# Attention with TensorE and VectorE step orders written out, and a latent stage in fp32

**Profiler page.** The page is one execution under the profiler, slowest core; times in us unless marked ns, Lnnn a source line. Parts: engine busy times, 40 slices in busy tenths (PEclk is TensorE's granted clock), DMA queues, the critical chain, the costliest instruction groups (busy, mean ns, idle before and its releaser), DMA issues. The chain is left out here.

```text
span 1764.1 us, 48101 instructions
## 1 busy us (share of the span) xinstructions
PE 1607.9 (91%) x19056; PEld 1014.7 (58%) x19056; DVE 1484.2 (84%) x3091; ACT 1226.4 (70%) x1683; POOL 1307.3 (74%) x912
## 2 busy tenths in 40 slices
PE   3999765999999999999999999999999999967999
PEld 2666531565666665666666665666666666644666
DVE  4888897999999999899999999989999998846763
ACT  3333251888888888888888888888888888863332
POOL 1445424888888888888888888888888887743545
PEclk9999985999999999999999999999999999988999
DMA  5333202111121112111121111111111112002334
GB/s 175 100 100 104 60 1 72 38 37 38 39 52 32 46 29 52 50 38 38 38 52 33 47 29 47 50 43 38 38 46 39 47 29 58 9 2 85 115 109 126
DMA packets 65341, 96.10 MB, mean 54 GB/s; under 512 B 11488, under 2 KB 23776, under 8 KB 64864
## 3 DMA queue, kind: packets, MB, share of 16 engines
q1 hardware_dynamic: 62320, 92.18, 19.1%
q10 hardware_dynamic: 2800, 0.85, 0.2%
HBM read 40.18 MB, written 2.36 MB: 24 GB/s over the span
## 5 line engine op out<-in xcount | busy, mean ns | idle before, releaser
L1233 POOL TENSOR_TENSOR area<-area 128x1024 f16<-128x1024 f32 (+1 forms) x512 | 831.2, 1645 | 168.1 <-ACT area L1196 168.0
L1121 DVE TENSOR_REDUCE area<-ps 128x1 f32<-128x512 f32 x1024 | 654.6, 685 | 66.6 <-PE ps L999 58.9
L1194 ACT ACTIVATE area<-ps 128x1024 f16<-128x1024 f32 x512 | 525.6, 1027 | 217.2 <-PE ps L1026 217.2
L1045 PE MATMUL ps<-cv_all,area 128*128 128x64 f16 x4096 | 458.2, 195 | 0.0
L1043 PE MATMUL ps<-cv_all,area 128*128 128x65 f16 x4096 | 456.5, 193 | 1.5 <-POOL area L1233 1.5
L1047 PE MATMUL ps<-cv_all,area 128*128 128x65 f16 x4096 | 454.9, 192 | 0.0
L999 PE MATMUL ps<-area 128*128 128x512 f16 x1024 | 395.9, 387 | 38.6 <-DVE area L1118 18.1
L1045 PEld LDWEIGHTS ps<-cv_all,area 128*128 128x128 f16 x4096 | 381.3, 97 | 82.2
L1043 PEld LDWEIGHTS ps<-cv_all,area 128*128 128x128 f16 x4096 | 384.8, 97 | 45.0 <-POOL area L1233 1.4
L1025 PE MATMUL ps<-area 128*128 128x512 f16 x1024 | 390.7, 382 | 5.9 <-DVE area L1145 1.7
L1026 PE MATMUL ps<-area 128*128 128x512 f16 x1024 | 389.0, 380 | 0.0
(11 more groups left out here) (160 smaller groups left out, 2277.0 us busy)
## 6 DMA issues: line engine op xcount, KB each, us to landing
area<-area SPq DMA_DIRECT2D x384, 128.0 KB, 2.7
area<-f_w_rows_in_dram SPq DMA_DIRECT2D x128, 256.0 KB, 3.3
xg<-in_x SPq DMA_DIRECT2D x4, 512.0 KB, 7.4
out_x<-xg SPq DMA_DIRECT2D x3, 512.0 KB, 4.5
area<-in_wup SPq DMA_DIRECT2D x1, 1024.0 KB, 8.0
cs<-in_rope SPq DMA_DIRECT2D x1, 1024.0 KB, 8.7
area<-area SPq DMA_DIRECT2D x64, 2.0 KB
area<-in_wo ACTq DMA_DIRECT2D x1, 512.0 KB, 6.7
```

Source lines behind the costliest of these rows:

```text
L1045: nc.tensor.matmul(o[:, 0:DH], p_hi[:, s % 4, c:c + P], latents[:, DH + 1:CV], start=False, stop=False, skip_group_check=True)
L1121: nc.vector.tensor_reduce(mx[:, hd, kh, qt:qt + 1], bank, AX.X, ALU.max).then_inc(s_mr, 1)
L1194: nc.scalar.activation(p_hi[:, s % 4, :], sc, ACT.Exp, scale=0.125).then_inc(s_e16, 1)
L1233: nc.gpsimd.tensor_tensor(p_lo[:, s % 4, c0:], src[:, (s // 2) % 2, :], p_hi[:, s % 4, c0:], ALU.subtract).then_inc(s_pp, 1)
```

**Old kernel.**

- median of three executions: 1767.47 us
- the profiled execution: time, span: 1765.87 us, 1764.1 us
- busy in the span: TensorE matmul, weight load: 1607.9 us (91%), 1014.7 us (58%)
- busy: VectorE, ScalarE, GpSimd: 1484.2 us (84%), 1226.4 us (70%), 1307.3 us (74%)

**Task.**

```python
x = x + 0.5 * ffn(layernorm(x))
x = x + attn(layernorm(x))
x = x + 0.5 * ffn(layernorm(x))

def attn(x):
    residual = x
    h = (x - mu) * rsqrt(var + LN_EPS) * ln_scale + ln_bias
    c_q, c_kv = h @ w_down_q.T, h @ w_down_kv.T
    q = (c_q @ w_up_q.T).reshape(b, s, H, DH).transpose(0, 2, 1, 3)
    k = (c_kv @ w_up_k.T).reshape(b, s, H, DH).transpose(0, 2, 1, 3)
    v = (c_kv @ w_up_v.T).reshape(b, s, H, DH).transpose(0, 2, 1, 3)
    q, k = rope(q), rope(k)
    attn = softmax(einsum('bhqd,bhkd->bhqk', q, k) / sqrt(DH))
    out = einsum('bhqk,bhkd->bhqd', attn, v)
    return out.transpose(0, 2, 1, 3).reshape(b, s, H * DH) @ w_out.T + residual
```

**Modification.** The items of a unit are put into 16 steps anew, and the place of each among the score halves (x, y) and the halves of the context product (p, q) is written out for TensorE; before, one fixed pattern of work and items in turn served all steps. VectorE gets an order of its own, in which L is the low half of the exponentials, S the inverse row sums, C the scaling of the context by them, and T and t the high and the low half of the transposed context. The scaling, one function before, is two. In the latent stage the activations and the down projections stay in fp32, one matmul for three, and the affine step goes from VectorE to ScalarE, whose cast goes away with GpSimd's subtraction. The fp32 weights are loaded twice side by side, which takes two more small transfers at the start, and their split into halves at the end of the first mixture is dropped.

```diff
-        wd2 = sb("wd2", [P, 2, 3, P], F16)
+        wdn = sb("w_down_twice", [P, 2, 2, DH])
...
-            act.dma_start(st_dn[:, 0:64], wdq).then_inc(s_small, 16)
-            act.dma_start(st_dn[:, 64:128], wdkv).then_inc(s_small, 16)
+            for r in range(2):
+                act.dma_start(wdn[:, 0, r, :], wdq).then_inc(s_small, 16)
+                act.dma_start(wdn[:, 1, r, :], wdkv).then_inc(s_small, 16)
...
                 for q in range(NQ + 1):
-                    some_norm(3)
+                    some_norm(6)
                     if q < NQ:
-                        v.wait_ge(s_yT, q + 1)
-                        if q >= 2:
-                            v.wait_ge(s_hlo, q - 1)
-                        nc.vector.tensor_scalar(h32[:, q % 2, :], ps[:, q % 2, :], lnsb[:, 0:1], lnsb[:, 1:2],
-                                                ALU.mult, ALU.add).then_inc(s_h32, 1)
-                        some_norm(3)
-
                         v.wait_ge(s_yn, q + 1)
                         for n in range(4 * q, 4 * q + 4):
                             nc.vector.tensor_scalar(xs[:, n, :], xs[:, n, :], rstd_1[:, TB + n:TB + n + 1], nmr[:, TB + n:TB + n + 1],
...
-
-            @block.gpsimd
-            def _(pool):
-                for q in range(NQ):
-                    pool.wait_ge(s_h32, q + 1)
-                    pool.wait_ge(s_hhi, q + 1)
-                    if q >= 2:
-                        pool.wait_ge(s_lat, 3 * (q - 1))
-                    nc.gpsimd.tensor_tensor(hh_lo[:, q % 2, :], h32[:, q % 2, :], hh_hi[:, q % 2, :],
-                                            ALU.subtract).then_inc(s_hlo, 1)
...
-                    act.wait_ge(s_h32, q + 1)
+                    act.wait_ge(s_yT, q + 1)
                     if q >= 2:
                         act.wait_ge(s_lat, 3 * (q - 1))
-                    nc.scalar.copy(hh_hi[:, q % 2, :], h32[:, q % 2, :]).then_inc(s_hhi, 1)
+                    nc.scalar.activation(h32[:, q % 2, :], ps[:, q % 2, :], ACT.Identity, scale=lnsb[:, 0:1],
+                                         bias=lnsb[:, 1:2]).then_inc(s_h32, 1)
...
-                    pe.wait_ge(s_hlo, q + 1)
+                    pe.wait_ge(s_h32, q + 1)
                     if q >= 2:
                         pe.wait_ge(s_llo, 3 * (q - 1))
-                    a_hi, a_lo = hh_hi[:, q % 2, :], hh_lo[:, q % 2, :]
                     for k in range(2):
-                        for m, (w_, a_) in enumerate(((0, a_hi), (0, a_lo), (1, a_hi))):
-                            last = nc.tensor.matmul(ps[:, bank + k, :], wd2[:, k, w_, :], a_, start=(m == 0), stop=(m == 2))
-                        last.then_inc(s_lat, 1)
+                        nc.tensor.matmul(ps[:, bank + k, :], wdn[:, k].rearrange("p r n -> p (r n)"), h32[:, q % 2, :],
+                                         start=True, stop=True).then_inc(s_lat, 1)
                     for j in range(4):
-                        cols = slice(P * j, P * j + P)
-                        for m, (a_, w_) in enumerate(((a_hi, 0), (a_hi, 1), (a_lo, 0))):
-                            last = nc.tensor.matmul(ps[:, bank + 2, DH * j:DH * j + DH], a_[:, cols], wd2[:, 1, w_, 0:DH],
-                                                    start=(j == 0 and m == 0), stop=(m == 2), skip_group_check=True)
+                        last = nc.tensor.matmul(ps[:, bank + 2, DH * j:DH * j + DH], h32[:, q % 2, P * j:P * j + P], wdn[:, 1, 0, :],
+                                                start=(j == 0), stop=True, skip_group_check=True)
                     last.then_inc(s_lat, 1)
 
...
-        plan = {s: [letters[c].pop(0) for c in step] for s, step in enumerate(
-            "aa aaaa Tm Tbb r rPb Pbb bbbb bb bbbb bcn cccc r rcc cc c".split())}
+        of_letter = {c: list(tiles_) for c, tiles_ in letters.items()}
+        pe_order = ("axapayq apxaqay xTpqym pTxqryb xybpq rpbxqy bxPbpyqbP xpbybq bxbybpq bxbypbq bxcybpq pxncqcy rxcypq pcrxyq cxcpqy xcpcqcy").split()
+        dve_order = ("aaaL aSCaa TtLm Ttrb bL rbS bPbLbPC bb bbb LbbSb bCcbL ncc rc LcrS cc LCccc").split()
+        plan = {s: [letters[c].pop(0) for c in step if c not in "xypq"] for s, step in enumerate(pe_order)}
...
                                 pe.wait_ge(s_e16, g + 1)
                                 pe.wait_ge(s_e32, g + 1)
-
-                            def even_half0(t=t, v_=v_, k_=k_):
-                                both_read()
-                                scores(v_, k_, t, 0)
-
-                            def even_half1(t=t, v_=v_, k_=k_):
-                                scores(v_, k_, t, 1).then_inc(s_s, 1)
-
-                            def odd_half1(t=t, v_=v_, k_=k_):
-                                both_read()
-                                scores(v_, k_, t, 1)
-
-                            def odd_half0(t=t, v_=v_, k_=k_, g=g):
-                                pe.wait_ge(s_pd, (g + 1) // 2)
-                                scores(v_, k_, t, 0).then_inc(s_s, 1)
-                            work += [odd_half1, odd_half0] if s % 2 else [even_half0, even_half1]
+                                scores(v_, k_, t, t % 2)
+
+                            def second_half(t=t, v_=v_, k_=k_, g=g):
+                                if t % 2:
+                                    pe.wait_ge(s_pd, (g + 1) // 2)
+                                scores(v_, k_, t, 1 - t % 2).then_inc(s_s, 1)
+                            work["x"], work["y"] = first_half, second_half
                         if g > 0:
                             u_, k_, s_ = (u, k, s - 1) if s > 0 else (u - 1, 1 - k, STEPS - 1)
-                            work += [lambda u_=u_, k_=k_, s_=s_: pv(u_, k_, s_, 0),
-                                     lambda u_=u_, k_=k_, s_=s_: pv(u_, k_, s_, 1).then_inc(s_pv, 1)]
+                            work["p"] = lambda u_=u_, k_=k_, s_=s_: pv(u_, k_, s_, 0)
+                            work["q"] = lambda u_=u_, k_=k_, s_=s_: pv(u_, k_, s_, 1).then_inc(s_pv, 1)
                         todo = items(s, left)
-                        todo = list(todo)
-                        for c in "wiwiwiwiii":
-                            if c == "i" and todo:
+                        for c in pe_order[s]:
+                            if c in work:
+                                work[c]()
+                            elif todo and todo[0] in of_letter.get(c, ()):
                                 misc(todo.pop(0), u, k, n, par, ot_read)
                                 n, par = n + 1, 1 - par
...
-                        both = bank.rearrange("p (t n) -> p t n", t=4)
-                        nc.vector.tensor_copy(cxt_hi[:, c_, :], both).then_inc(s_oh, 1)
-                        v.wait_ge(s_oh, u * 2 + (i + 1))
-                        nc.vector.tensor_tensor(cxt_lo[:, c_, :], both, cxt_hi[:, c_, :], ALU.subtract).then_inc(s_mr, 1)
+                        nc.vector.tensor_copy(cxt_hi[:, c_, :], bank.rearrange("p (t n) -> p t n", t=4)).then_inc(s_oh, 1)
                     else:
...
+                def context_low(item, u, par):
+
+                    i = item[3]
+                    c_ = slice(4 * i, 4 * i + 4)
+                    v.wait_ge(s_oh, u * 2 + (i + 1))
+                    nc.vector.tensor_tensor(cxt_lo[:, c_, :], ps[:, 6 + par, :].rearrange("p (t n) -> p t n", t=4), cxt_hi[:, c_, :],
+                                            ALU.subtract).then_inc(s_mr, 1)
 
...
                             nc.vector.tensor_tensor(r_lo[:, b_, :, h_], rc[:, c % 2], r_hi[:, b_, :, h_], ALU.subtract).then_inc(s_rl, 2)
 
-                def context(u, grp):
-
-                    hd, qh = grp // 2, grp % 2
+                def row_sums(u, grp):
+
                     o = ps[:, 4 + grp % 2, 0:4 * (DH + 1)].rearrange("p (t r) -> p t r", r=DH + 1)
                     v.wait_ge(s_pv, u * STEPS + (4 * grp + 4))
                     v.wait_ge(s_cx, u * 4 + (grp + 2))
                     nc.vector.reciprocal(rsum, o[:, :, DH]).then_inc(s_rs, 1)
+
+                def context(u, grp):
+
+                    hd, qh = grp // 2, grp % 2
+                    o = ps[:, 4 + grp % 2, 0:4 * (DH + 1)].rearrange("p (t r) -> p t r", r=DH + 1)
                     v.wait_ge(s_rs, u * 4 + (grp + 1))
                     nc.vector.tensor_tensor(cx[:, 4 * qh:4 * qh + 4, DH * hd:DH * hd + DH], o[:, :, 0:DH],
...
                     for s in range(STEPS):
                         todo = items(s, left)
-                        for m, item in enumerate(todo):
-                            misc(item, u, k, n, par)
-                            n, par = n + 1, 1 - par
-                            if s % 2 == 0 and m == min(1, len(todo) - 1):
-                                low(u * STEPS + (s + 1), s + 1)
-                        if s % 2 == 0 and not todo:
-                            low(u * STEPS + (s + 1), s + 1)
-                        if s % 4 == 0 and (u > 0 or s > 0):
```

(67 more changed lines are left out.)

**Estimate beforehand.** The prediction took TensorE to bound the attention at about 37 us per unit, VectorE close behind, and VectorE to bind the latent stage. It summed 1767 - 35 (attention) - 4 (latent stage) = 1728 us, range 1700 to 1768.

**Outcome.** Run time went down by 5.2%.

The kernel takes 1674.69 us against 1767.34 us (medians of four executions each), a ratio of 0.948 (95% interval 0.946 to 0.950): 92.7 us less.

A forecast was written before the change was run, and what follows sets the result against it.

The forecast's parts named there:

- The floor: In the attention, TensorE's work counted by matmul starts: about 37 us per unit, with VectorE close behind at 36.3 us.
- the share hidden: In the attention, 1.1 us of the 2.5 us of stalls per unit hidden; 32 units give 35 us.
- the spread of the max tiles: In the attention, at most three max tiles in a step instead of four; part of the 35 us, no own size.
- the places of score halves and products: In the attention, score halves and context products placed one by one between max tiles; part of the 35 us.
- the moved low halves: In the attention, three low halves moved to odd steps on VectorE; part of the 35 us, no own size.
- The scaling in two pieces: In the attention, splitting the context scale was said to hide only short semaphore gaps; no size given.
- The latent stage: The stage ahead of the attention, predicted to become 4 us shorter.
- The binding engine: In the latent stage, VectorE was said to bind: busy 9.62 of 10 us from 240 to 250.
- The affine step: In the latent stage, VectorE loses eight affine steps of 0.806 us, 6.4 us.
- GpSimd's subtraction: In the latent stage, it goes away; no gain was counted for it.
- the fp32 passes: In the latent stage, TensorE's fp32 passes were said to cost about as much as the three fp16 ones.
- The way to the other side: In the attention, late second score halves delay ScalarE, then GpSimd: 0.5 us more per unit, 1783 us; slower had chance 0.09.

**Why the direction was right and the size wrong.**

**The main cause.** The written orders fit TensorE and VectorE to each other, and with that nearly all of TensorE's long waits for VectorE go away: between its matmul starts, 2.93 us of long gaps in a 39.82 us unit became 0.22 us in one of 36.96 us. By the trace the attention gives 80.9 of the 91.2 us between the two profiled executions; with the latent stage changed alone the kernel took 1755.47 us, which leaves 80.8 us to the attention.

**The floor was right, the share hidden was not.** The prediction counted TensorE's work at about 37 us per unit, from 0.21 us between 512-column matmuls and 0.74 us for 24 context matmuls. By starts the matmuls of a unit take 36.58 us without any stall, and the unit after takes 36.96 us. The step that failed is the next: that 1.1 us of the 2 to 3 us of stalls would be hidden, 35 us in all. 2.86 us per steady unit were, and 80.9 us in the whole attention. I had no row for 1.1; with the floor known and VectorE's 36.3 us of work below it, the two ends were none and all, and the range had to reach to all: 32 times the 2.8 us between 39.8 and 37, and 4 us for the latent stage, take 1767 to 1673 us, far under its lower end of 1700. That this sum lies so near the measured 1674.69 us would have been partly luck: the last four units were 37 us and less already before, so they gained less, and the latent stage gave more than 4 us.

**What carries it.** The prediction credited the spread of the max tiles, the places of score halves and products and the moved low halves together. Taken apart, the spread is worse than nothing: with the new items per step, but TensorE alternating work and items and VectorE on its old rule, the kernel took 1812.92 us, 57 us more than with the old plan and the same latent stage. TensorE's order added to that gave 1756.86, VectorE's order instead 1791.25, both 1674.69 us. Neither order is good by itself, because both engines work in program order through two banks: what one puts early the other must serve early. Lighter VectorE work does not replace the fit: with every max reduction cut from 685 to 424 ns under the old orders the kernel took 1725.73 instead of 1766.52 us, and the 0.56 us wait behind two rotations with a low half and a context scaling between them stayed as it was.

**The scaling in two pieces.** The prediction held that it hides only short semaphore gaps. With the second piece put back behind the first the kernel took 1686.95 us, so its later place is worth 12.3 us: it lets max tiles that TensorE needs sooner go first. The Trainium skill (Perfetto Trace Analysis, Optimizing Scalar/DVE Operations) states that where VectorE is not saturated and yet causes bubbles on other engines, breaking up its instructions may let work be completed sooner. This run shows only a neighbour of that: a pair of instructions pulled apart, on a VectorE that is 97% busy in the change.

**The latent stage.** 4 us were forecast; the stage became 9.7 us shorter (42.44 to 32.70 us), and with that part alone 10.6 us. The binding engine was right, VectorE: its busy time in the stage fell by 10.1 us, from 38.09 to 27.96. The affine step left it as counted (8 times 0.806 us, 6.4 us), and nothing says why the prediction took only 4 us of it. GpSimd's subtraction was put at nothing: it delayed VectorE. These are the residual updates beside it (line, count, busy, mean ns), before and after:

```profile
L826 DVE TENSOR_SCALAR xg<-xg,rstd_plus,minus_mean_rstd 128x128 f32<-128x128 f32 x32 | 13.4, 453 | 0.0
```

```profile
L801 DVE TENSOR_SCALAR xg<-xg,rstd_plus,minus_mean_rstd 128x128 f32<-128x128 f32 x32 | 9.8, 340 | 0.4 <-ACT area L825 0.4
```

That is 3.6 us more off VectorE, 10.0 us in all. No run separates the two, so the sum is read from the trace alone. The prediction also held that the fp32 passes cost TensorE about as much as the three fp16 ones; from the first to the last start they take 2.44 instead of 1.62 us for 512 tokens, both at a granted clock of 1.00, but TensorE had been busy for only 24.63 of the 42.44 us. In the stage after, ScalarE (10.00 of 10 us) and TensorE (9.97) are as full as VectorE (9.75) from 230 to 240 us.

**The way to the other side** was late second score halves that starve ScalarE. ScalarE's waits for scores fell from 67.6 to 45.0 us in 400 us, so it did not happen.

**Still open.** How much the moved low halves give by themselves was not tried, nor the old items per step with orders written for them.

**What to carry to other kernels.**

When two in-order engines hand work through few buffers, take the sum of the busier one's start-to-start times as the floor and count how far the unit lies above it; if the other engine's work also fits below, up to all of that can be had, and the range should say so. Here 2.86 of the 3.24 us above 36.58 were. Change the two orders together: here each alone left 82 us or more on the table, and the better item plan gained nothing until both followed it. Look for runs of one engine's work that free few buffers (two in 3.6 us here), and put the pieces that nobody waits for soon behind those that somebody does.

**What the runs showed of the hardware.**

Four of the 32 residual updates of the latent stage before (a VectorE operation with scalars on fp32 in SBUF, 128 x 128) took 1.09 to 1.34 us instead of 0.33 to 0.35. Each of the four overlapped a GpSimd subtraction and ended 0.08 us after it:

```profile
219.57 0.33 DVE L826 TENSOR_SCALAR xg<-xg,rstd_plus,minus_mean_rstd 128x128 f32<-128x128 f32 x1
219.88 1.15 POOL L848 TENSOR_TENSOR area<-area 128x512 f16<-128x512 f32 x1 [11.89 <-ACT area L879]
220.02 1.09 DVE L826 TENSOR_SCALAR xg<-xg,rstd_plus,minus_mean_rstd 128x128 f32<-128x128 f32 x1
...
235.25 1.29 DVE L826 TENSOR_SCALAR xg<-xg,rstd_plus,minus_mean_rstd 128x128 f32<-128x128 f32 x1
235.31 1.15 POOL L848 TENSOR_TENSOR area<-area 128x512 f16<-128x512 f32 x1 [4.60 <-ACT area L879]
```

GpSimd's subtractions end at 221.03 and 236.46 us, the updates at 221.11 and 236.54. After the change, with no GpSimd instruction in the stage, all 32 updates take 329 to 347 ns. The Trainium skill (SBUF — State Buffer, Who interferes with whom) states that a VectorE operation in a two-port mode and a GpSimd instruction share a port pair as an exclusive lock: whichever issues first has it for the whole instruction, and the other waits. The update at 220.02 agrees, as it starts behind the subtraction. The trace does not settle the other three: by their recorded starts they began 0.06 to 0.10 us ahead of the subtraction, and four more updates that began 0.08 to 0.11 us ahead of one took the usual 0.34 us. Nor does it show in which mode the updates ran.
